# Tile placement in SBUF: starts of large tiles at multiples of 64 bytes instead of 512

**Profiler page.** How to read it: one execution, slowest core, us unless ns; L and a number is a source line. 1 busy time by engine, 2 the same in 40 slices (tenths; PEclk the granted TensorE clock), 3 DMA queues, 4 the chain that set the end, 5 groups by cost and what they waited for, 6 DMA issues and landing times.

```text
span 622.1 us, 8968 instructions
## 1 busy us (share of the span) xinstructions
PE 555.4 (89%) x2728; PEld 449.4 (72%) x2728; DVE 354.3 (57%) x851; ACT 213.4 (34%) x372; POOL 92.4 (15%) x112
## 2 busy tenths in 40 slices
PE   0458979886899999889999999999999999999994
PEld 0335747565688888766888887888878888888884
DVE  5627999967777776874524346344463344543222
ACT  1203333313566683333512226112253122341120
POOL 5212453421600004310000010000100000100001
PEclk9858989877899999997999999999999999999998
DMA  5553644543784658760000000000000000000000
GB/s 148 130 163 72 180 74 129 127 130 114 270 306 141 198 106 280 187 158 2 1 0 2 1 35 1 0 2 0 18 17 0 0 0 0 34 0 0 0 0 34
DMA packets 57752, 47.57 MB, mean 76 GB/s; under 512 B 37278, under 2 KB 48542, under 8 KB 57316
## 3 DMA queue, kind: packets, MB, share of 16 engines
q1 hardware_dynamic: 52108, 28.34, 17.7%
q0 software_dynamic: 5616, 18.88, 9.3%
HBM read 40.58 MB, written 2.10 MB: 69 GB/s over the span
## 4 chain that ended last, share of the span: by engine, by line
PE 67%; DVE 3%; issue 2%; ACT 1%; POOL 0%; DVEq 0%; ACTq 0%; POOLq 0%
PE ps L788 51%; PE ps L564 5%; PE ps L567 3%; PE ps L566 2%; PE ps L552 2%; DVE xn L1084 1%; PE ps L759 1%; PE ps L558 1%; PE ps L560 1%; ACT al L1012 1%; PE ps L559 1%; PE ps L773 1%; ACT h L1047 0%; DVE sc L1325 0%; DVE x L1296 0%
## 5 line engine op out<-in xcount | busy, mean ns | idle before, releaser
L788 PE MATMUL ps<-hBt,h 128*128 128x512 f32 x512 | 117.4, 390 | 0.0
L788 PE MATMUL ps<-hA,h 128*128 128x512 f32 x512 | 117.2, 390 | 0.0
L788 PEld LDWEIGHTS ps<-hA,h 128*128 128x128 f32 x512 | 95.9, 188 | 20.3 <-DVE hA L1371 0.4
L788 PEld LDWEIGHTS ps<-hBt,h 128*128 128x128 f32 x512 | 95.8, 188 | 20.2 <-DVE hBt L1371 0.4
L1047 ACT ACTIVATE h<-ps,scol 128x512 f32<-128x512 f32 x64 | 44.1, 690 | 175.4 <-PE ps L788 175.2
L788 PE MATMUL ps<-xT,w 128*128 128x512 f32 x256 | 60.6, 396 | 0.3 <-issue 0.3
L788 PEld LDWEIGHTS ps<-xT,w 128*128 128x128 f32 x256 | 46.6, 190 | 13.6 <-DVE h L1366 2.3
L1386 DVE CAST hBt<-h 128x512 fp32r<-128x512 f32 x32 | 13.7, 427 | 73.7 <-ACT h L1047 73.7
L1386 DVE CAST hA<-h 128x512 fp32r<-128x512 f32 x32 | 13.7, 427 | 70.0 <-ACT h L1047 70.0
L407 POOL TENSOR_TENSOR rstd<-ve,mhalf 128x4 f32<-128x4 f32 x16 | 16.4, 1023 | 249.4 <-DVE ve L1079 249.3
L564 PE MATMUL ps<-xT,l 128*128 128x512 f32 x96 | 40.4, 421 | 4.8 <-issue 2.6
(11 more groups left out here) (169 smaller groups left out, 930.2 us busy)
## 6 DMA issues: line engine op xcount, KB each, us to landing
looked<-w_all_in SPq DMA_DIRECT2D x16, 704.0 KB, 4.6
h<-w_all_in POOLq DMA_DIRECT2D x16, 512.0 KB, 7.1
V<-ctx_in SPq DMA_DIRECT2D x32, 128.0 KB, 4.5
Qb<-xT SPq DMA_DIRECT2D x64, 64.0 KB, 2.5
w<-w_all_in POOLq DMA_DIRECT2D x3, 1024.0 KB, 7.0
x<-x_in SPq DMA_DIRECT2D x4, 512.0 KB, 4.0
kstA<-ctxT_in SPq DMA_DIRECT2D x4, 512.0 KB, 5.9
kstC<-ctxT_in SPq DMA_DIRECT2D x4, 512.0 KB, 5.8
```

What stands on the lines that cost most here:

```text
L788: last = mm(o, a, b, start=(k == 0 and p == 0), stop=(k == n_k - 1 and p == 1))
```

**Timings so far.**

| what | value |
|---|---|
| median of three executions | 623.7 us (622.28 to 627.57) |
| the profiled execution: its time / its span | 623.7 us / 622.1 us |
| PE busy | 555.4 us (89%) |
| PE weight loads busy | 449.4 us (72%) |
| DVE / ACT / POOL busy | 354.3 / 213.4 / 92.4 us |
| mean granted TensorE clock | 0.953 of full speed |

**Task.**

```python
x = x + xattn0(layernorm(x), ctx, ctx)   # 8 heads: exp(gate sums) * (q k^T), normalised, @ v, layernorm
x = x + ffn0(layernorm(x))               # 256 -> 768 (silu(gate) * up) -> 256, int weights / 127
x = x + xattn1(layernorm(x), ctx, mask)  # relu(x W) diag . relu(ctx W), masked softmax, @ ctx
x = x + ffn1(layernorm(x))               # 256 -> 1024 (silu * linear) -> 1024 gelu -> 1024 gelu -> 256
```

**Patch.** The constant `ROW` (512) goes, and with it both roundings. `base` is rounded to 64 bytes and begins at byte 16,512, which is 128 past a multiple of 512; `work` is no longer rounded at all and lands 320 past one. `mk` (the mask as integers), which shared bytes with `ot`, is placed behind `V`; `graw` and `gsum`, which shared the same bytes, are placed behind `hm`. `mk` ends 320 bytes past the end of `hBt`, so `h1`, `h2`, `Qb` and `hB` begin 128 past a multiple of 512. No instruction, transfer, wait or shape is added or removed; only addresses differ.

```diff
-ROW = 4 * P
-    base = [(nc.sbuf_base + ROW - 1) // ROW * ROW]
+    base = [(nc.sbuf_base + 63) // 64 * 64]
...
-        shared_at = [base[0]]
-        mk = place([shared_at[0]], "mk", [P, Q, S], I32)
-        graw = place(shared_at, "graw", [P, 3 * KD, 2 * NH], F32)
-        gsum = place(shared_at, "gsum", [P, KD, 2 * NH], F32)
         ot = place(base, "ot", [P, 2, D], F32)
...
-        work = (base[0] + ROW - 1) // ROW * ROW
-        r1 = [work]
+        r1 = [base[0]]
         l0 = place(r1, "l0", [P, 2, 2, KD, HB], F32R)
         l0d = place(r1, "l0d", [P, 2, MB, D], F32R)
         kT = place(r1, "kT", [P, 2, 2, KD, GT], F32R)
         V = place(r1, "V", [P, 2, Q, NH + 2, VW], F32)
-        c1 = [work]
+        mk = place(r1, "mk", [P, Q, S], I32)
+        c1 = [base[0]]
...
-        d1 = [work]
+        d1 = [base[0]]
         hA = place(d1, "hA", [P, 2, MD, GT], F32R)
         hBt = place(d1, "hBt", [P, 2, MD, GT], F32R)
...
         hm = place(a3, "hm", [P, 2, NH, DH], F32)
+        graw = place(a3, "graw", [P, 3 * KD, 2 * NH], F32)
+        gsum = place(a3, "gsum", [P, KD, 2 * NH], F32)
```

More of the change, by code:

```diff
@@ L174, in two_layers @@
         alT = place(c1, "alT", [P, Q, S], F32)
-        assert c1[0] <= work + 36 * 1024
-        d1 = [work]
+        assert c1[0] <= base[0] + 36 * 1024
+        d1 = [base[0]]
         hA = place(d1, "hA", [P, 2, MD, GT], F32R)
```

**Estimate beforehand.** The prediction took TensorE to bound the kernel, by the time of one matmul in the last stage. It summed 623.7 + 0 and about a microsecond for stage A transfers to 625 us, range 620 to 642.

**After the run.** Change in run time: +0.96%.

Over 20 executions each, the kernel took 628.93 us (624.82 to 630.97) against 622.96 us before: a ratio of 1.0096, 95% interval 1.0078 to 1.0115. It is slower by a small amount, some 6 us, that is clear of the noise. The ratios compare only executions at the usual speed and leave out a few that were slower as a whole, so they can differ a little from the ratio of the two medians.

The account below looks back on a forecast made before the run.

Parts of the forecast that it names:

- What bounds the kernel: In the last 242 us TensorE is busy for 233.02 us at clock 0.99; only the time of one matmul counts.
- Order of work and moved tiles: mk, graw and gsum move to bytes whose other users run in other stages; no wait is touched, so order stays.
- The sum, 623.7 + 0 and about a microsecond for transfers of stage A: Whole kernel: 623.7 us before, 0 for the new addresses, about a microsecond for unpriced stage A transfers, giving 625 us.
- the rival: Straddling weight blocks or rows cost 10 ns per last-stage matmul: 635 us, about 645 with earlier stages; slower by over 1%: 0.30.
- The evidence for that zero: Er, 32 bytes past a multiple of 512, loaded in 156 ns against 182 for aligned xn blocks; called weak, no penalty.
- The rows show no sign of a conflict: Getting faster needs tile positions relieving a conflict; both wide operand pairs take 390 ns; faster by over 1%: 0.07.
- 390 ns as the time of one matmul: In the last stage, 768 of 1,119 matmuls take 390 ns each, each with a 188 ns weight load beside it.

**Why the prediction was right in its range and wrong in its mechanism.**

The main cause: in stage D, 1,024 wide matmuls multiply hA and hBt (streamed rows of 2,048 bytes) with h1 and h2 (weight blocks of 512 bytes). Where the two operands begin at different remainders modulo 512 bytes, as the change left them, a product costs 235 ns of busy time instead of 229. That is 3.2 us for each of two groups of 512, 6.4 us in all, on an engine that sets the end. The kernel took 628.93 us against 622.96 before (1.0096, 1.0078 to 1.0115). With one edit to the kernel after the change, h1, h2 and the tiles that share their bytes 192 bytes higher, so that h1 and h2 began at the same remainder as hA and hBt, it took 622.45 us against 623.82 for the kernel before, and the two groups fell back from 120.4 and 120.6 us to 117.1 and 117.4.

- **What bounds the kernel: held.** The prediction said that TensorE alone sets the end in the last stage. Its busy time from 286 us on grew by 5.3 us (326.72 to 331.99) and the span by 5.4.
- **Order of work and moved tiles: held.** It said that moving mk, graw and gsum (the mask and the tiles of the gate) changes nothing. With the stage tiles rounded to 512 again and those three still in their new places, the kernel took 623.24 us against 623.82.
- **The sum, 623.7 + 0 and about a microsecond for transfers of stage A: failed.** The term for stage D should have been +6.4 us of wide products. Smaller gains of other products brought that to 5.3 us for stage D, which is nearly all of the 5.4 us of the profiled span. Stage D also began at the same time, at 285.7 us before and 285.8 after, so nothing is left for the transfers. The range of 620 to 642 held the time because it had been stretched upwards for the rival below, whose mechanism was not the one at work; that is luck. The central 625 rested on a zero.
- **The evidence for that zero: failed.** It took the loads of Er, a small weight tile 32 bytes past a multiple of 512, as a sign that an address off 512 is free: 156 ns a load. That statement was true and beside the point. A load took 188 ns in mean before and after; what grew was the idle time ahead of the loads, 20.3 to 23.3 us for the group of hA. A load's duration cannot show a cost that lies in the spacing of products.
- **The rival: right side, nearly twice the size, wrong mechanism.** It let every block or row that straddles a boundary pay 10 ns on 1,119 matmuls, 11 us in all, for 635 us. Its other figure, about 645 us if the earlier stages pay too, does not follow: 10 ns on all 2,728 matmuls would be 27 us, for 651 us. With every tile shifted by 192 bytes alike, so that all of them straddled, the kernel took 623.09 us against 622.97 (95% interval of the ratio 0.9986 to 1.0040). What costs is that the two operands of one product differ: with the weights alone 128 bytes higher it took 628.51 us, with the streamed tiles alone at 320 past a multiple 625.91.
- **"The rows show no sign of a conflict": failed.** It read equal times of the two wide groups as a sign that positions do not matter. Both pairs had all their starts on multiples of 512, so the rows of before held one case only.
- **390 ns as the time of one matmul: loose.** That is the recorded duration, and products overlap. Busy time by count is 229 ns.

The Trainium skill, "TensorE: Matmul & The Clock Gate", section "Step-by-step: what each phase is for", gives TensorE two independent read ports, one for the streamed operand and one for the weights, and "SBUF — State Buffer", section "SBUF: two separate sides", says that TensorE never waits on anyone, meaning the other engines. By the first of these, loading a block takes nothing from the product that runs, and the layout would be free. The runs do not agree with that: at full clock, busy 119.68 of 120 us, TensorE did 550 products where it had done 560, and only addresses differed. They say nothing against the second, as TensorE's idle time in stage D did not grow (9.3 us before, 9.0 after).

By "SBUF — State Buffer" in the Trainium skill, section "Operand start alignment", an operand must start at a multiple of its element size, and this is about legality, not speed. The run with all tiles shifted alike agrees as far as it goes: starts 320 bytes past a multiple of 512 were allowed.

Left open: why the distance counts at all, and how the price depends on it. Products of hA and hBt with h1 and h2 took 6.3 ns more each with starts of 320 for the rows and 128 for the weights (6.4 us / 1,024), 5.4 ns more with 0 and 128, and 2.0 ns more with 320 and 0. So the direction counts too: modulo 512, weights 192 bytes below the rows cost 6.3 ns, and weights 192 bytes above them 2.0. No wide pair lay 256 bytes apart, so the runs do not tell a period of 512 bytes from one of 256; a period of 128 is out, as weights 128 bytes above the rows lost 5.5 us. A collision of the weight load with the stream that it overlaps would fit, but no run separates it from other causes inside the engine. Nor do the rows explain more than about 1 of the 3 us that the run with the streamed tiles alone at 320 lost.

**What to carry to other kernels.**

Where TensorE is the bound and weights are loaded for every product of 512 columns, give the weight block and the streamed row the same remainder modulo 512 bytes; 0 and 320 did equally well here. Dropping a rounding is safe only if every pair keeps its distance, and one tile in between, here mk, which ends 320 bytes past the end of hBt, breaks it. Look for such a loss in busy time by count, not in the duration of a load, which was 188 ns either way.

**What the runs showed of the hardware.**

- The busy time of a 128x512 fp32r product with a load each went from 229 to 235 ns through addresses alone, and back through 192 bytes. From start to start, hA and hBt with h1 and h2 kept an even 226 to 227 ns before (10th to 90th percentile); after, it was 230 to 236.
- Products of 256 columns went the other way. With weights and rows at one remainder, the group of l0d with hB took 24.1 us (before; all tiles shifted alike; the kernel after with its stage tiles rounded) and 24.0 us (the kernel after with h1, h2 and hB 192 bytes higher). At different remainders it took 23.3 us (after) and 23.6 us (streamed tiles alone at 320), but 23.9 us in two kernels: hB 128 bytes higher with l0d at 0, and l0d at 384 with hB at 256. The four groups of 256 columns together gained 2.4 us by the change, against 6.4 us lost by the wide ones.
- Products of xT with l0, in stage B, follow the rule less clearly in their sums. Their two groups took 80.0 to 80.3 us together in the three kernels with both at one remainder, and 81.2 to 81.5 us in three with different ones. In two more with l0 128 bytes below xT modulo 512 they took 80.5 and 79.6 us. The granted clock is uneven in that stage: 0.93 between 150 and 230 us before, and 0.97 in the run with 79.6 us.
- Matmul records can be missing: the page after counts 2,720 on PE and 2,728 loads. The groups of hA and hBt are complete at 512 each.
